# Moving the sort's last turns and the default rows to later items of the first gather stage

## The chip, the cores and the metric

The kernel runs on one core of one Trainium2 chip. The metric is the device time of one execution in microseconds (us). Before the change three executions took 5158.11, 5165.31 and 5167.69 us; the median is 5165.31 us. A further execution, taken with the hardware profiler, took 5164.06 us, of which the span from the first to the last instruction is 5162.2 us. All rows below come from that profiled execution.

## What is computed

The input is a table `x` of 100,000 nodes with 128 features each, and 50,000 edges (`src`, `dst`, sorted by `dst`). Four graph layers follow one another, each added to its input and normalised by row:

```python
edge_index = jnp.stack([src, dst])
x = _layernorm(x + _L0_gnn_ref(x, edge_index, W, att, bias))     # graph attention, softmax over src, 4 heads
x = _layernorm(x + _L1_gnn_ref(x, Wq, Wk, Wv, Wo, edge_index))   # dot-product attention over dst
x = _layernorm(x + _L2_gnn_ref(x, edge_index, W0, b0, W1, b1))   # two graph convolutions
x = _layernorm(x + _L3_gnn_ref(x, edge_attr_3, edge_weight, src, dst, 100000, ...))   # tensor-product messages
return x
```

In the first layer a score is worked out per edge and head, and the softmax runs over all edges with the same `src`. The edges stand in the order of `dst`, so the kernel sorts them by `src` itself:

```python
alpha = _leaky_relu(s_src[row] + s_dst[col])
ex = jnp.exp(alpha - m[row])              # m: segment maximum over row (= src)
out = jax.ops.segment_sum(ex / denom[row] * h[col], col, num_segments=N)
```

A node with no incoming edge has `out = 0`, so its row after the first layer is just the normalised `x + bias`. The kernel writes such "default rows" for all 100,000 nodes beforehand.

## The kernel before, in words

The program is a row of nine stages with a barrier of all engines between two of them. The change lies in the second, `scores_and_sort` (L471), which runs from about 50 us to about 1083 us of the span. Three pieces of work share it.

**The gathers and the scores.** The edges are cut into 98 items of 512 edges (`ITEMS`). For each item GpSimd issues eight indirect DMAs of 64 KB (L534, L536), which fetch the rows of `x` for `dst` and `src` into `xd[u]` and `xs[u]`; there are four such buffers, so GpSimd must not begin item q before TensorE has turned item q-4 and SyncE's store of its `xd` has landed. TensorE turns an item's eight 128x128 blocks (`turn`, L755 and L757) when all eight gathers have landed, ScalarE copies the turned blocks from PSUM to SBUF (`copy`, L787 and L788), TensorE multiplies them by the attention vectors two items later (`score`, L764 and L765), ScalarE takes the scores (`take`, L793), and SyncE stores them (L819) and the gathered rows (L815).

**The sort.** VectorE sorts 65,536 keys, laid out as 128x512, by a network of minima and maxima. Exchanges between partitions need the tile turned, and that is TensorE's work (L778): VectorE raises `records_ready`, TensorE turns the tile into the PSUM tile `flip`, VectorE copies it out. There are 20 such turns. The text calls them T0 to T19. Up to T11 they serve the sort of the keys, T12 and T13 turn the records, T14 and T15 the merge with `dst` (tile `merged`), T16 and T17 a carry over the partitions (tile `ends`), T18 and T19 the way back (`merged`).

**The default rows.** After the sort VectorE, in the same instruction stream, adds the bias to a piece of rows of `x` (L736), measures it (L1382) and works out the scale. ScalarE takes the roots (L798, L800) and applies them (L1433). A piece has 128 x `WIDE` rows. There are four buffers for the loaded piece, two for the finished one. SyncE loads (L823) and stores (L830). The last piece overlaps the one before it, so that the pieces cover the 100,000 rows exactly.

Each engine has one queue and works in order. `pipeline` (L131) writes out an engine's work slot by slot: in slot q a part with lag k works on item q-k. TensorE does, in slot q, the score of item q-2 and then the turn of item q. `TURN_SLOTS` puts the sort's turn n in front of slot `TURN_SLOTS[n]`: TensorE first turns all items below that number, and then stands still until VectorE has the sort's tile ready. ScalarE does in slot q: apply piece q-`BEFORE`-1, root of piece q-`BEFORE`, take item q-2, copy item q-1. SyncE does in slot q: store piece q-`BEFORE`-2, load piece q-`BEFORE`+2, store the scores of item q-3, store `xd` of item q.

Of the kernel before, what the change touches and what calls it, by code (L numbers as in the profile page):

```python
# [49 lines left out]
EPS = 1e-5  # L50
ROW1 = D + 4
ROWA = 8
WIDE = 12
WIDES = -(-N // (P * WIDE))
HALVES = -(-N // (P * 4))
BEFORE = 32
T12_Z = EP + N
NB = 8
MUL = 32
# [2 lines left out]
assert CHUNKS == 4 * ITEMS and EP >= E and N < PAD_ID  # L62


TURN_SLOTS = [9, 9, 11, 11, 13, 13, 15, 15, 17, 17, 19, 19, 21, 22, 24, 25, 27, 27, 29, 31]
SORTED_SLOT = 27


# [62 lines left out]
def pipeline(engine, *parts, first=0, last=None):  # L131
    parts = [(f, lag, more[0] if more else ITEMS) for f, lag, *more in parts]
    latest = max(lag for _, lag, _ in parts)
    last = max(lag + count for _, lag, count in parts) if last is None else last
    whole = min(lag + count for _, lag, count in parts) - 1
    start = max(2 + -(-latest // BUFS), -(-first // BUFS))
    end = min(last, whole) // BUFS

    def slot(t, u):
        for f, lag, count in parts:  # L140
            v = u - lag
            if not isinstance(t, int) or 0 <= BUFS * t + v < count:
                f(t + v // BUFS, v % BUFS)
    if end <= start:
        start = end = last // BUFS
    for q in range(first, min(start * BUFS, last)):
        slot(q // BUFS, q % BUFS)
    if end > start:
        with engine.Fori(start, end) as t:
            for u in range(BUFS):  # L150
                slot(t, u)
    for q in range(max(first, end * BUFS), last):
        slot(q // BUFS, q % BUFS)
# [11 lines left out]
def node_rows(table, t, u, width, count):  # L165


    base = N - P * width if is_item(t, u, count - 1) else t * (BUFS * P * width) + u * (P * width)
    return table[bass.ds(base, P * width), :].rearrange("(p g) d -> p g d", g=width)
# [301 lines left out]
def scores_and_sort(nc, A, T, K):  # L471
    with ExitStack() as ctx:
# [5 lines left out]
        al = [sb(f"al{u}", [P, 4, HEADS]) for u in range(BUFS)]  # L478
        x = [sb(f"x{u}", [P, WIDE, D]) for u in range(BUFS)]
        o = [sb(f"o{u}", [P, WIDE, ROW1]) for u in range(2)]  # L480
        key = [sb(f"key{i}", [P, SORTF]) for i in range(2)]
# [25 lines left out]
        x_loaded, x_used, o_stored, o_zeroed = sems("x_loaded"), sems("x_used"), sems("o_stored"), sem("o_zeroed")  # L507
        sd1 = [sb(f"sd1{u}", [P, WIDE]) for u in range(BUFS)]
        rs1 = [sb(f"rs1{u}", [P, WIDE]) for u in range(BUFS)]
        inverted = sems("inverted")  # L510
        second_root, ratio = sems("second_root"), sems("ratio")
        norm = norm_of(sb, sems, K["quarter_eps2"], x, [tile[:, :, 0:D] for tile in o] * 2, width=WIDE, bufs=2)
        flip = ps("flip", [P, 2, SORTF])
# [236 lines left out]
        def _(pe):  # L750
# [19 lines left out]
            for n, halves in enumerate(turns):  # L770
                upto = TURN_SLOTS[n]
                if upto > place_now:
# [10 lines left out]
        def _(act):  # L783
# [11 lines left out]
            def root(t, u):  # L795
# [5 lines left out]
            act.wait_ge(o_zeroed, 2)  # L801
            pipeline(act, (lambda t, u: norm_apply(norm, act, t, u, o_stored), BEFORE + 1, WIDES), (root, BEFORE, WIDES),
                     (take, 2), (copy, 1))

        @block.sync
        def _(sp):
# [18 lines left out]
            def store_o(t, u):  # L825
# [4 lines left out]
                sp.dma_start(node_rows(T["t12"][EP:EP + N], t, u, WIDE, WIDES), o[u % 2][:]).then_inc(o_stored[u], 16)  # L830
            parts = [(store_o, BEFORE + 2, WIDES), (load_x, BEFORE - 2, WIDES), (store_al, 3), (store_xd, 0)]
            pipeline(sp, *parts, first=0, last=SORTED_SLOT)
# [524 lines left out]
def norm_of(sb, sems, eps, y, o, width=G, root_degree=None, bufs=BUFS, ps=None):  # L1357

    norm = {"y": y, "o": o, "eps": eps, "root_degree": root_degree, "width": width, "bufs": bufs}
    for name, shape in [("stats", [P, width, 6]), ("diff", [P, width]), ("mv", [P, width, 2]), ("sd", [P, width]),
                        ("rs", [P, width]), ("nb", [P, width])]:
        norm[name] = [sb(f"{name}{u}", shape) for u in range(BUFS)]
    norm["sums"], norm["squares"] = [tile[:, :, 0] for tile in norm["mv"]], [tile[:, :, 1] for tile in norm["mv"]]
    norm["var"], norm["odd"], norm["gap"] = norm["squares"], None, norm["diff"]
    norm["links"] = 4
    if ps is not None:
        small = ps("small", [P, BUFS, 10 * width])
        norm["stats"] = [small[:, u, 0:6 * width].rearrange("p (g k) -> p g k", k=6) for u in range(BUFS)]  # L1370
        norm["gap"], norm["sums"], norm["squares"] = [[small[:, u, k * width:(k + 1) * width] for u in range(BUFS)] for k in (6, 7, 8)]
        norm["odd"] = [sb(f"odd{u}", [P, width, 3]) for u in range(BUFS)]
        norm["links"] = 5
        norm["plain"] = [small[:, u, 9 * width:10 * width] for u in range(BUFS)]
    for name in ("stats_ready", "root_ready", "scale_ready", "normed", "chain", "weighted"):
        norm[name] = sems(f"norm_{name}")
    return norm
# [51 lines left out]
def norm_apply(norm, act, t, u, stored, by=16):  # L1429
    act.wait_ge(norm["scale_ready"][u], t + 1)  # L1430
    wait_item(act, stored, t, u, norm["bufs"], by)
    for g in range(norm["width"]):
        ac = act.activation(norm["o"][u][:, g, :], norm["y"][u][:, g, :], ACT.Identity,  # L1433
                            bias=norm["nb"][u][:, g:g + 1], scale=norm["rs"][u][:, g:g + 1])
    ac.then_inc(norm["normed"][u], 1)
# [1046 lines left out]
```

## Time and profile before

| | before |
|---|---|
| runs, us | 5158.11, 5165.31, 5167.69 |
| profiled execution, us | 5164.06 |
| its span, us | 5162.2 |
| GpSimd (POOL) busy | 3661.0 us, 71% |
| VectorE (DVE) busy | 3401.2 us, 66% |
| TensorE (PE) busy | 3180.8 us, 62% |
| ScalarE (ACT) busy | 2870.2 us, 56% |
| DMA moved | 862.51 MB, mean 167 GB/s |

The shares are averages over nine stages. No engine is busy all the time, and what limits a stage is read from the waits inside it. A DMA issued by GpSimd shows as a busy row on POOL (the time to describe the transfer). The issues of SyncE show as rows of SPq, and a transfer's landing shows through whoever waits for it.

### The profile page before, as it was taken

How to read it: one execution, taken by the hardware profiler on the slowest of the kernel's cores; microseconds unless marked ns; L12 is line 12 of the kernel's file. 1: busy time of each engine (PE TensorE's matmuls, PEld its weight loads, DVE VectorE, ACT ScalarE, POOL GpSimd, SP SyncE). 2: the span in 40 equal slices, each digit the busy share in tenths (PEclk: the TensorE clock that was granted, in tenths of full speed). 3: DMA queues.
4: the chain of work that ended last, by engine and by line, in shares of the span. 5: the costliest groups of instructions: out<-in, count | busy, mean ns of one | idle time of the engine just before them, and what ended most of it. 6: DMA issues, size and time to landing. Idle time of an engine off the chain costs nothing. (4 is left out here: it accounts for less than half of the span.)

```text
span 5162.2 us, 72321 instructions
## 1 busy us (share of the span) xinstructions
PE 3180.8 (62%) x15758; PEld 2424.3 (47%) x15758; DVE 3401.2 (66%) x11834; ACT 2870.2 (56%) x7165; POOL 3661.0 (71%) x3635
## 2 busy tenths in 40 slices
PE   3545555536662566256477746766888787777773
PEld 3545555534441444155466644444555465555552
DVE  6587555558887777467499973333677766566664
ACT  0105666638883888358357762333455566666663
POOL 5777777767775777468677717776777677777777
PEclk9555555559986988689689878888556599898987
DMA  2326777868882777446478858887677632222222
GB/s 72 78 71 207 238 240 238 241 129 250 251 250 63 223 228 224 128 149 202 137 200 223 220 158 249 224 226 206 192 210 208 182 77 73 71 73 70 71 73 60
DMA packets 821519, 862.51 MB, mean 167 GB/s; under 512 B 161544, under 2 KB 595309, under 8 KB 820667
## 3 DMA queue, kind: packets, MB, share of 16 engines
q1 hardware_dynamic: 705096, 673.45, 42.5%
q0 software_dynamic: 112896, 179.36, 15.6%
q10 hardware_dynamic: 3314, 7.36, 0.4%
q8 instruction: 72, 1.18, 0.1%
q14 instruction: 141, 1.16, 0.1%
HBM read 494.56 MB, written 370.75 MB: 168 GB/s over the span
## 5 line engine op out<-in xcount | busy, mean ns | idle before, releaser
L1929 POOL DMA_INDIRECT gs_xs<-t_t,kept_idx_b x392 | 369.8, 943 | 229.2 <-issue 118.9
L1035 POOL DMA_INDIRECT t_alpha<-gsm_raw,gsm_edge_idx x392 | 386.2, 985 | 165.8 <-issue 117.7
L2193 POOL DMA_INDIRECT mss_xs<-t_x,kept_idx_a x392 | 388.1, 990 | 144.8 <-issue 117.9
L2185 POOL DMA_INDIRECT out_dram<-mss_o,kept_scat_idx x392 | 395.5, 1009 | 119.4 <-issue 118.5
L534 POOL DMA_INDIRECT sort_xd<-in_x_dram,kept_dst_idx x392 | 380.1, 970 | 140.3 <-issue 118.5
L2049 POOL DMA_INDIRECT gs_xs<-t_z,kept_idx_a x392 | 379.2, 967 | 139.2 <-issue 119.2
L1598 POOL DMA_INDIRECT att_xs<-t_t,kept_idx_a x392 | 371.8, 948 | 134.2 <-issue 116.4
L1025 POOL DMA_INDIRECT gsm_raw<-t_al,kept_idx_b x392 | 378.8, 966 | 124.2 <-issue 118.9
L1227 PE MATMUL gsm_hp<-kept_w,gsm_zT 128*128 128x128 f32 x1568 | 257.8, 314 | 337.1 <-ACT gsm_zT L1093 337.1
L536 POOL DMA_INDIRECT sort_xs<-in_x_dram,kept_src_idx x392 | 379.4, 968 | 119.5 <-issue 118.6
L216 PE MATMUL gs_tp<-kept_ident,gs_xs 128*128 128x128 f32 x784 | 268.2, 361 | 267.8 <-DMA gs_xs<-t_t,kept_idx_b 146.1
L1227 PEld LDWEIGHTS gsm_hp<-kept_w,gsm_zT 128*128 128x128 f32 x1568 | 216.7, 214 | 388.3 <-ACT gsm_zT L1093 388.3
L755 PE MATMUL sort_tpd<-kept_ident,sort_xd 128*128 128x128 f32 x392 | 108.9, 434 | 384.3 <-DMA sort_xs<-in_x_dram,kept_src_idx 384.3
L1433 ACT ACTIVATE gsm_o<-gsm_y,gsm_nb,gsm_rs 128x128 f32<-128x128 f32 x784 | 323.7, 490 | 24.0 <-DVE gsm_nb L1425 23.4
L2006 DVE TENSOR_TENSOR_SCAN gs_sc<-gs_goes,gs_sc,gs_tp 128x512 f32<-128x512 uint8 x98 | 125.4, 1280 | 315.6 <-PE gs_tp L217 315.6
L793 ACT COPY sort_al<-sort_sps 128x16 f32<-128x16 f32 x98 | 16.8, 171 | 549.3 <-PE sort_sps L765 549.1
L216 PEld LDWEIGHTS gs_tp<-kept_ident,gs_xs 128*128 128x128 f32 x784 | 144.5, 184 | 371.4 <-DMA gs_xs<-t_t,kept_idx_b 178.2
L2311 ACT ACTIVATE mss_o<-mss_y,mss_nb,mss_rs 128x128 f32<-128x128 f32 x392 | 161.2, 482 | 280.3 <-DMA out_dram<-mss_o,kept_scat_idx 277.5
L1433 ACT ACTIVATE sort_o<-sort_x,sort_nb,sort_rs 128x128 f32<-128x128 f32 x792 | 312.2, 488 | 0.8 <-DMA t_t<-sort_o 0.8
L1991 ACT ACTIVATE gs_o<-gs_hp,kept_dlast2B 128x128 f32<-128x128 f32 x392 | 112.2, 369 | 312.1 <-PE gs_hp L1976 307.1
L217 PE MATMUL gs_tp<-kept_ident,gs_own 128*128 128x128 f32 x784 | 263.5, 354 | 0.0
L755 PEld LDWEIGHTS sort_tpd<-kept_ident,sort_xd 128*128 128x128 f32 x392 | 73.4, 225 | 391.7 <-DMA sort_xs<-in_x_dram,kept_src_idx 391.7
(556 smaller groups left out, 11061.9 us busy)
## 6 DMA issues: line engine op xcount, KB each, us to landing
t_t<-sort_o SPq DMA_DIRECT2D x66, 792.0 KB
t_x<-gsm_o SPq DMA_DIRECT2D x196, 264.0 KB
sort_x<-in_x_dram SPq DMA_DIRECT2D x66, 768.0 KB
gsm_x<-t_t SPq DMA_DIRECT2D x196, 256.0 KB
t_z<-gsm_z SPq DMA_DIRECT2D x196, 256.0 KB
out_dram<-gsm_o SPq DMA_DIRECT2D x196, 256.0 KB, 3.1
t_t<-l_o SPq DMA_DIRECT2D x49, 528.0 KB, 3.1
att_own<-t_t SPq DMA_DIRECT2D x98, 264.0 KB
```

Of the source, the lines that this page charges most:

```text
L216: pe.matmul(out, lhsT=a, rhs=ident[:], start=True, stop=False, is_transpose=True)
L534: pool.indirect_dma_start(xd[u][:, j, :], None, A["x"], bass.IndirectOffsetOnAxis(K["dst_idx"][:, c:c + 1], 0)).then_inc(gathered[u], 16)
L536: pool.indirect_dma_start(xs[u][:, j, :], None, A["x"], bass.IndirectOffsetOnAxis(K["src_idx"][:, c:c + 1], 0)).then_inc(gathered[u], 16)
L1025: pool.indirect_dma_start(raw[:, c, 0:HEADS], None, T["al"], bass.IndirectOffsetOnAxis(from_idx[:, c:c + 1], 0)).then_inc(gathered[u], 16)
L1035: pool.indirect_dma_start(T["alpha"], bass.IndirectOffsetOnAxis(edge_idx[:, c:c + 1], 0), raw[:, c, :], None).then_inc(scattered[u], 16)
L1227: mm = pe.matmul(hp[u % 2][:, j, :], zT[u][:, j, :], K["w1"][:], start=True, stop=True)
L1433: ac = act.activation(norm["o"][u][:, g, :], norm["y"][u][:, g, :], ACT.Identity, bias=norm["nb"][u][:, g:g + 1], scale=norm["rs"][u][:, g ...
L1598: pool.indirect_dma_start(xs[:, q % RING, j, :], None, T["t12"][0:EP + N], bass.IndirectOffsetOnAxis(K["idx_a"][:, c:c + 1], 0)).then_inc( ...
L1929: pool.indirect_dma_start(xs[u][:, j, :], None, T["t12"], bass.IndirectOffsetOnAxis(K["idx_b"][:, c:c + 1], 0)).then_inc(gathered[u], 16)
L2049: pool.indirect_dma_start(xs[u][:, j, :], None, T["z1"], bass.IndirectOffsetOnAxis(K["idx_a"][:, c:c + 1], 0)).then_inc(gathered[u], 16)
L2185: pool.indirect_dma_start(T["out"], bass.IndirectOffsetOnAxis(K["scat_idx"][:, c:c + 1], 0), o[q % BUFS][:, j, :], None, bounds_check=N - ...
L2193: pool.indirect_dma_start(xs[q % BUFS][:, j, :], None, T["x3"], bass.IndirectOffsetOnAxis(K["idx_a"][:, c:c + 1], 0)).then_inc(gathered[q ...
```

## The change

Three tables or sizes are altered. No instruction is written in another way.

```diff
-WIDE = 12
+WIDE = 13
 WIDES = -(-N // (P * WIDE))
 HALVES = -(-N // (P * 4))
-BEFORE = 32
+BEFORE = 36
...
-TURN_SLOTS = [9, 9, 11, 11, 13, 13, 15, 15, 17, 17, 19, 19, 21, 22, 24, 25, 27, 27, 29, 31]
+TURN_SLOTS = [9, 9, 11, 11, 13, 13, 15, 15, 17, 17, 19, 19, 21, 23, 26, 28, 31, 31, 34, 36]
 SORTED_SLOT = 27
```

T13 to T19 stand in front of slots 23, 26, 28, 31, 31, 34 and 36 in place of 22, 24, 25, 27, 27, 29 and 31. The default rows are cut into 61 pieces of 1664 rows (`WIDES`) in place of 66 of 1536. A piece's load, root, apply and store stand four items later: the first load in slot 34 (30 before), the last store in slot 98 (99 before).

TensorE's queue before, from the turn of item 21 to T16. A name ends in its buffer number, so `sort_xs1` is item 21, `sort_xs2` item 22 and so on; L778 is a turn of the sort; the eight rows of a score and the first half of each turn are left out.

```order
L757 MATMUL sort_tps1<-kept_ident,sort_xs1 128x128 x4
L778 MATMUL sort_flip<-kept_ident,sort_rec0 128x128 x8
...
L757 MATMUL sort_tps0<-kept_ident,sort_xs2 128x128 x4
...
L757 MATMUL sort_tps1<-kept_ident,sort_xs3 128x128 x4
L778 MATMUL sort_flip<-kept_ident,sort_merged0 128x128 x8
...
L757 MATMUL sort_tps0<-kept_ident,sort_xs0 128x128 x4
L778 MATMUL sort_flip<-kept_ident,sort_merged0 128x128 x8
...
L757 MATMUL sort_tps1<-kept_ident,sort_xs1 128x128 x4
...
L757 MATMUL sort_tps0<-kept_ident,sort_xs2 128x128 x4
L778 MATMUL sort_flip<-kept_ident,sort_ends 128x128 x8
```

The same queue now, from the turn of item 22 on.

```order
L757 MATMUL sort_tps0<-kept_ident,sort_xs2 128x128 x4
L778 MATMUL sort_flip<-kept_ident,sort_rec0 128x128 x8
...
L757 MATMUL sort_tps1<-kept_ident,sort_xs3 128x128 x4
...
L757 MATMUL sort_tps0<-kept_ident,sort_xs0 128x128 x4
...
L757 MATMUL sort_tps1<-kept_ident,sort_xs1 128x128 x4
L778 MATMUL sort_flip<-kept_ident,sort_merged0 128x128 x8
...
L757 MATMUL sort_tps0<-kept_ident,sort_xs2 128x128 x4
...
L757 MATMUL sort_tps1<-kept_ident,sort_xs3 128x128 x4
L778 MATMUL sort_flip<-kept_ident,sort_merged0 128x128 x8
```

T14 (the first `merged0`) has item 25 in front of it and no longer item 23, T15 has item 27 and no longer item 24.

ScalarE's queue before, where the default rows enter it (take, copy, copy of one slot, then the roots of piece 0):

```order
L793 COPY sort_al1<-sort_sps 128x16
L787 COPY sort_xdT0<-sort_tpd0 128x512
L788 COPY sort_xsT0<-sort_tps0 128x512
L798 ACTIVATE sort_sd0<-sort_mv0,kept_quarter_eps2 128x12
L800 ACTIVATE sort_sd10<-sort_mv0,kept_eps 128x12
L793 COPY sort_al2<-sort_sps 128x16
L787 COPY sort_xdT1<-sort_tpd1 128x512
L788 COPY sort_xsT1<-sort_tps1 128x512
L1433 ACTIVATE sort_o0<-sort_x0,sort_nb0,sort_rs0 128x128 x12
```

The same rows now, which stand four slots further on in the queue:

```order
L793 COPY sort_al1<-sort_sps 128x16
L787 COPY sort_xdT0<-sort_tpd0 128x512
L788 COPY sort_xsT0<-sort_tps0 128x512
L798 ACTIVATE sort_sd0<-sort_mv0,kept_quarter_eps2 128x13
L800 ACTIVATE sort_sd10<-sort_mv0,kept_eps 128x13
L793 COPY sort_al2<-sort_sps 128x16
L787 COPY sort_xdT1<-sort_tpd1 128x512
L788 COPY sort_xsT1<-sort_tps1 128x512
L1433 ACTIVATE sort_o0<-sort_x0,sort_nb0,sort_rs0 128x128 x13
```

Twelve more rows (four slots of take, copy, copy) stand ahead of the roots of piece 0, and an apply has 13 instructions in place of 12. GpSimd's queue is unchanged. VectorE's differs only in the number and the width of the pieces.

## Rows read from the trace of the kernel before

**Rows 1.** GpSimd's waits, 50 to 1064 us: total us, times, longest.

```profile
POOL sort_xd L534 <- PE sort_tps L757: 21.8, 3, 10.9
```

**Rows 2.** Timeline of POOL: start, us, engine, line, operation, idle before it and releaser.

```profile
304.99 1.17 POOL L536 DMA_INDIRECT sort_xs<-in_x_dram,kept_src_idx  x1 [0.31 <-issue]
...
315.88 1.17 POOL L536 DMA_INDIRECT sort_xs<-in_x_dram,kept_src_idx  x1 [0.30 <-issue]
...
336.62 1.02 POOL L536 DMA_INDIRECT sort_xs<-in_x_dram,kept_src_idx  x1 [0.30 <-issue]
...
368.50 0.94 POOL L536 DMA_INDIRECT sort_xs<-in_x_dram,kept_src_idx  x1 [0.30 <-issue]
380.36 1.28 POOL L534 DMA_INDIRECT sort_xd<-in_x_dram,kept_dst_idx  x1 [10.92 <-PE sort_tps L757]
...
412.27 1.25 POOL L534 DMA_INDIRECT sort_xd<-in_x_dram,kept_dst_idx  x1 [9.84 <-PE sort_tps L757]
```

**Rows 3.** Timeline of PE: T13 to T16, an item's turn, T18, T19.

```profile
290.38 1.97 PE L778 MATMUL sort_flip<-kept_ident,sort_rec 128*128 128x128 f32 x8 [12.88 <-DVEq L599]
...
321.28 1.97 PE L778 MATMUL sort_flip<-kept_ident,sort_merged 128*128 128x128 f32 x8 [18.90 <-DVEq L665]
...
338.14 1.97 PE L778 MATMUL sort_flip<-kept_ident,sort_merged 128*128 128x128 f32 x8 [9.87 <-DVEq L665]
...
369.53 1.12 PE L778 MATMUL sort_flip<-kept_ident,sort_ends 128*128 128x128 f32 x4 [19.40 <-DVEq L700]
...
378.53 1.06 PE L757 MATMUL sort_tps<-kept_ident,sort_xs 128*128 128x128 f32 x4
...
404.51 1.97 PE L778 MATMUL sort_flip<-kept_ident,sort_merged 128*128 128x128 f32 x8 [19.91 <-DVEq L665]
...
427.31 1.97 PE L778 MATMUL sort_flip<-kept_ident,sort_merged 128*128 128x128 f32 x8 [10.81 <-DVEq L665]
```

**Rows 4.** SyncE's queue: the store of item 24's gathered rows.

```profile
307.72 0.33 SPq L815 DMA_DIRECT2D t_xdst<-sort_xd  x1
```

**Rows 5.** Timeline of VectorE: last instruction of the sort, first of the default rows.

```profile
432.76 0.43 DVE L732 TENSOR_SCALAR sort_part<-sort_moved 128x512 f32<-128x512 f32 x1
433.10 1.75 DVE L736 TENSOR_TENSOR sort_x<-sort_x,sort_shift 128x1536 f32<-128x1536 f32 x1
434.89 2.42 DVE L1382 BATCH_NORM_STATS2 sort_stats<-sort_x 128x6 f32<-128x128 f32 x12
```

**Rows 6.** GpSimd's groups, 380-402.4, then 500-1063 us: busy us, mean ns, idle.

```profile
L534 POOL DMA_INDIRECT sort_xd<-in_x_dram,kept_dst_idx x8 | 9.3, 1163 | 13.1 <-PE sort_tps L757 10.9 <-issue 2.1
L536 POOL DMA_INDIRECT sort_xs<-in_x_dram,kept_src_idx x8 | 8.2, 1024 | 2.4 <-issue 2.1 <-PE sort_tps L757 0.3
...
L534 POOL DMA_INDIRECT sort_xd<-in_x_dram,kept_dst_idx x226 | 213.3, 944 | 68.9 <-issue 68.9
```

**Rows 7.** Stretches: length, PE, PEld, DVE, ACT, POOL busy, PEclk, DMA share, GB/s.

```profile
369.00:436.00 67.00, 32.95 (x154) 31.75 (x154) 57.86 (x92) 5.75 (x15) 36.09 (x34) 0.50 0.32 88
500.00:1063.00 563.00, 294.10 (x1366) 289.15 (x1364) 315.66 (x1242) 353.11 (x963) 425.55 (x451) 0.50 0.80 239
...
445.00:463.00 18.00, 15.74 (x72) 14.83 (x72) 16.30 (x66) 17.94 (x50) 13.65 (x15) 0.50 1.03 306
463.00:480.00 17.00, 9.27 (x43) 8.69 (x41) 13.51 (x49) 15.59 (x44) 12.77 (x14) 0.50 1.03 317
```

**Rows 8.** DMA issues, 500 to 1063 us: count, KB each.

```profile
t_t<-sort_o SPq DMA_DIRECT2D x56, 792.0 KB
sort_x<-in_x_dram SPq DMA_DIRECT2D x55, 768.0 KB
```

**Rows 9.** VectorE's waits, 500 to 1063 us.

```profile
DVE sort_rs L744 <- DMA t_t<-sort_o: 209.4, 56, 5.3
```

**Rows 10.** Timeline at the stage's end: the last gather, the last scores taken.

```profile
1063.04 0.94 POOL L536 DMA_INDIRECT sort_xs<-in_x_dram,kept_src_idx  x1 [0.31 <-issue]
...
1077.55 0.17 ACT L793 COPY sort_al<-sort_sps 128x16 f32<-128x16 f32 x1 [3.66 <-PE sort_sps L765]
```

## Prediction, made before the changed kernel ran

> **What bounds the kernel now.** The page gives no engine that is busy throughout, so I read the stage that the change touches, in this order: stretches, GpSimd's waits, the timelines of GpSimd and TensorE side by side, the DMA views. The reader is to see three things.
>
> First, the stage goes at GpSimd's pace. From 500 to 1063 us it issues 451 gathers, one per 563/451 = 1.248 us, 9.99 us per item, and its waits there are the 0.3 us between two gathers alone [rows 6, 7]. The last gather is issued at 1063.98; what follows up to 1083 us (its landing, its turn, two scores, the store) is a fixed tail [rows 10]. A microsecond that GpSimd loses is a microsecond of the kernel.
>
> Second, GpSimd stands still only here: three times for a turn of TensorE four items back, 21.8 us in all [rows 1], the two large ones 10.92 and 9.84 us [rows 2]. Each count holds the ordinary 0.30 us, so 21.8 - 0.9 = 20.9 us are lost. The stall at 380.36 ends when TensorE finishes the turn of item 27 at 378.53 + 1.06 = 379.59 [rows 3].
>
> Third, why TensorE was late: it waited 12.88, 18.90, 9.87, 19.40, 19.91 and 10.81 us for VectorE's sort in front of T13, T14, T15, T16, T18 and T19 [rows 3], while landed items lay behind these waits in its queue. The busy time tells the same: from 369 to 436 us GpSimd is busy 36.09 of 67 us (54%), against 76% later [rows 7].
>
> **The change part by part.** *The turns.* I recompute when TensorE reaches each of them, with no stall of GpSimd. An item lands 1.6 us after its last gather: item 24 ends at 304.99 + 1.17 = 306.16, and its store is issued at 307.72, as soon as it has landed [rows 2, 4]. Its turn takes two rows like the one at 378.53, 2.0 us together [rows 3].
>
> - T13 is reached one item (about 10.7 us) later than at 290.38 - 12.88 = 277.5, at about 288.4; VectorE is ready at 290.3. It doesn't move.
> - T14: item 25 ends at 317.05 [rows 2], is turned by 317.05 + 1.6 + 2.0 = 320.7; T14 was at 321.28 [rows 3]. It doesn't move, by 0.6 us.
> - T15: item 27 ends at 337.64, is turned by 341.2, and T15 was at 338.14: VectorE waits 3.1 us more.
> - T16: item 30 ends at 369.44, is turned by 373.0. VectorE is ready at 369.5 + 3.1 = 372.6, so T16 is 3.5 us late in total.
> - T18 and T19: at 11.2 us per item (below) items 33 and 35 are turned by 406.6 and 429.0; VectorE is ready at 404.5 + 3.5 = 408.0 and 427.3 + 3.5 = 430.8. No more delay.
>
> TensorE's waits for the sort shrink to about 2 us each. GpSimd's limit is four items, about 40 us of work less the landing and the turn, so none of its stalls is left: gain 20.9 us. What is late next is VectorE: the sort ends 3.5 us later, at 433.2 + 3.5 = 436.7 [rows 5], and T15 and T16 become waits of VectorE for TensorE. Nobody waits for these 3.5 us except the default rows.
>
> *What the recovered time costs.* GpSimd's gathers are dearer beside the sort. From 380 to 402.4 us they take 1163 and 1024 ns in turn, an item 4 x (1.163 + 1.024) + 8 x 0.30 = 11.15 us; beside the default rows a gather takes 944 ns and an item 9.99 us [rows 6]. In 20.9 us more of issuing beside the sort GpSimd gets only 9.99/11.15 of the later pace: 20.9 x 0.104 = 2.2 us back. The sort's 3.5 us more cost 0.4 us by the same share. Bounds: no slowing at all (0), and every gather as dear as the dearest row, 1.28 us at 380.36 [rows 2]: 12.6 us per item, 21% of 24.4 us, 5.1 us. I take the mean of sixteen gathers of this very code, 2.6 us.
>
> The Trainium skill, "SBUF — State Buffer", section "Who interferes with whom", says that a VectorE instruction with two SBUF inputs holds off only a GpSimd instruction that reads SBUF, and infers that the descriptors of a DMA need only the write side. By that a gather would lose nothing beside the sort's exchanges and the gain would be the whole 20.9 us. The rows show 1.09 us in the mean there against 0.94, so I go by the rows.
>
> *The default rows.* Per item the queues move eight gathers of 64 KB (128 rows of 512 bytes), the 256 KB of `xd` back, and 768 and 792 KB [rows 8], 2328 KB or 2.384 MB; by 9.99 us that is the 239 GB/s of [rows 7]. With 13 in place of 12 the two large ones are 832 and 858 KB, so 2458 KB or 2.517 MB, 252 GB/s at the same pace. The cover for that is in the catch-up after the stalls: at 306 and 317 GB/s and a DMA share of 1.03, GpSimd issued 15 gathers in 18 us and 14 in 17, its full pace [rows 7]. Per piece VectorE gets (1.75 + 2.42)/12 = 0.35 us more [rows 5], ScalarE one L1433 more, which I put at 0.4, and the transfers 133 KB, at 306 GB/s 0.4; the loop through the two finished buffers has 209.4/56 = 3.7 us to spare per item, VectorE's wait for a store [rows 9]. Price 0.
>
> *The start of the rows.* In slot 36 ScalarE's root of piece 0 stands ahead of the copy of item 35, and waits for VectorE's measuring: 13/12 of the two rows of [rows 5], 4.5 us, and under 1 us of short instructions after the sort, so at about 442 us, when GpSimd is in item 36 or 37. TensorE's score 35 and turn 37 hang on that copy. GpSimd needs turn 37 for item 41, which it begins at about 476 us. With 6 to 7 us for copy, score and turn the measuring may come as late as 469, the sort may end as late as 464; it ends at 436.7. The cover is 27 us. The catch-up burst goes, since the slots now run in step with the gathers. The last piece is stored in slot 98, one earlier than now, so the rows do not take over the end.
>
> **Sum.** 20.9 - 2.2 - 0.4 = 18.3 us, against the profiled 5164.06 (span 5162.2 and 1.9 around it): 5145.8. The median of the runs lies 1.3 us above the profiled one, so 5147 us. With the bounds of the slower gathers, 15.8 to 20.9 us, it is 5144 to 5149.5; the last gather's landing (3.5 us, where item 24's took 1.6) may come 2 us sooner or later. The later stages begin after a barrier and do the same work.
>
> **The rivals.** *Slower: the DMA queues set the pace.* If 239 GB/s were what they yield in this mix, an item of 2.517 MB would take 10.53 us, 0.54 more, over 61 items 33 us; less 18.3 this is 15 us slower, 5180. It costs all of the gain from 9.99 + 18.3/61 = 10.29 us per item, that is with a ceiling below 245 GB/s. For it speaks that the share is 0.80 already, and that the 317 may draw on loads queued up; against it that GpSimd kept its pace through 35 us at a share of 1.03 [rows 7].
>
> *Half: the stall moves.* T14 has 0.6 us to spare. If the items land later beside the sort than item 24 did, T14 to T19 slip in turn, and each slip puts exchanges beside more gathers; together with dearer gathers and one item's worth of waiting in the start of the rows, about 9 us remain: 5156. Against it: the 27 us of cover.
>
> *Nothing: the end is not GpSimd's.* If the rows or a later stage gave the time back, 5165. For it speaks that 79% of the kernel lies behind this stage and that three runs scatter over 9.6 us; against it the barrier, and the tail that starts from the last gather [rows 10].
>
> **Chances.** Forecast 0.79, half 0.09, nothing 0.07, slower 0.05. A measurement of this kernel tells some 0.2% (10.3 us) from no change, a line at 5155. Faster: the forecast and a third of the half case, 0.82. Within 0.2%: the rest of that and nothing, 0.13. Slower: 0.05. The range is 5136 to 5160: the forecast with its bounds, the scatter of a median and the half case; outside stay nothing, slower and some 0.05 more.
>
> **What the profile would show.** GpSimd's waits for L757 gone, or under 2 us in all; TensorE's wait before T13 to T19 at 0 to 4 us each; VectorE waiting 3 us more for TensorE at T15 and about 0.4 more at T16; the first L736 at 436 to 438 us and 1.90 us long; from 500 us on 9.99 us per item, DMA share 0.83 to 0.86 and about 252 GB/s; the last gather at about 1045.7 us. I am wrong in the mechanism if GpSimd waits for an L757 or a landed store anywhere, and in the size if an item takes over 10.1 us beside the rows or over 11.5 us beside the sort.

## The result

The changed kernel takes 5143.27 us (median of five, 5141.33 to 5146.84), the kernel before it 5166.28 us in the same rounds: ratio 0.9957, 95% interval 0.9946 to 0.9968, so 17 to 28 us faster. Forecast was 5147 us, in a range of 5136 to 5160. On two more occasions its ratio was 0.9962 (0.9948 to 0.9976) and 0.9967 (0.9956 to 0.9977).

The profiled execution of the changed kernel took 5146.84 us. GpSimd's waits from 50 to 1064 us (total us, times, longest), the answer to [rows 1]:

```profile
POOL sort_xs L536 <- issue: 118.9, 390, 0.3
POOL sort_xd L534 <- issue: 118.8, 390, 0.3
POOL gsm_part L1018 <- POOLq L93: 18.6, 1, 18.6
```

No wait for TensorE is left; the third row (L93) is the barrier at the stage's end. TensorE's queue, the answer to [rows 3] (T13, T14, T15, the first of the two `ends` turns, T18, T19):

```profile
289.22 1.97 PE L778 MATMUL sort_flip<-kept_ident,sort_rec 128*128 128x128 f32 x8 [1.88 <-DVEq L599]
...
320.11 1.97 PE L778 MATMUL sort_flip<-kept_ident,sort_merged 128*128 128x128 f32 x8 [0.72 <-DVEq L665]
...
339.92 1.91 PE L778 MATMUL sort_flip<-kept_ident,sort_merged 128*128 128x128 f32 x8
...
371.26 1.11 PE L778 MATMUL sort_flip<-kept_ident,sort_ends 128*128 128x128 f32 x4 [0.30 <-DVEq L700]
...
406.61 1.97 PE L778 MATMUL sort_flip<-kept_ident,sort_merged 128*128 128x128 f32 x8 [4.08 <-DVEq L665]
...
429.42 1.97 PE L778 MATMUL sort_flip<-kept_ident,sort_merged 128*128 128x128 f32 x8 [4.63 <-DVEq L665]
```

Waits of 10 to 20 us have become waits of 0 to 4.6 us, and T15 finds VectorE waiting: the row has no idle time before it. This execution begins the sort some 1.2 us sooner than the one before (T13 at 289.22 and not 290.38), so the runs are compared from T13 on. The first default row, the last gather, and the first instruction of the next stage, answers to [rows 5, 10]:

```profile
435.20 1.88 DVE L736 TENSOR_TENSOR sort_x<-sort_x,sort_shift 128x1664 f32<-128x1664 f32 x1
...
1040.78 0.94 POOL L536 DMA_INDIRECT sort_xs<-in_x_dram,kept_src_idx  x1 [0.30 <-issue]
...
1060.31 0.13 POOL L1018 IOTA gsm_part<- 128x1 int32 x1 [18.59 <-POOLq L93]
```

From T13 to the end of the last gather it was 1063.98 - 290.38 = 773.6 us, and is 1041.72 - 289.22 = 752.5 us: 21.1 us. The kernel before began the next stage, 19.16 us after its last gather, with this row:

```profile
1083.14 0.13 POOL L1018 IOTA gsm_part<- 128x1 int32 x1 [19.16 <-POOLq L93]
```

The stretches, answers to [rows 7]:

```profile
369.00:436.00 67.00, 38.29 (x176) 36.42 (x176) 57.80 (x89) 5.76 (x15) 52.07 (x50) 0.50 0.48 117
445.00:463.00 18.00, 11.37 (x52) 10.79 (x52) 15.20 (x63) 17.04 (x49) 13.53 (x15) 0.50 0.81 253
...
500.00:1045.00 545.00, 280.85 (x1303) 276.07 (x1304) 316.61 (x1221) 361.63 (x973) 409.63 (x434) 0.50 0.81 248
```

GpSimd is busy 52.07 us where it was 36.09, with 50 gathers in place of 34, and the burst after the sort (306 GB/s at a share of 1.03) has become 253 GB/s at 0.81, the level of the rest.

### The profile page after: what moved, and what is told of

Its sections match the earlier page's. It is cut to its first block and busy times, and to the rows that moved or that the text cites. A ratio compares the mean times of both kernels' runs of the same rounds, so it can differ in the third digit from the quotient of the medians.

```text
span 5144.9 us, 72170 instructions
## 1 busy us (share of the span) xinstructions
PE 3166.0 (62%) x15758; PEld 2414.5 (47%) x15758; DVE 3394.4 (66%) x11785; ACT 2871.6 (56%) x7156; POOL 3664.3 (71%) x3635
## 5 line engine op out<-in xcount | busy, mean ns | idle before, releaser
L216 PEld LDWEIGHTS gs_tp<-kept_ident,gs_xs 128*128 128x128 f32 x784 | 148.0, 189 | 364.6 <-DMA gs_xs<-t_t,kept_idx_b 173.9
L793 ACT COPY sort_al<-sort_sps 128x16 f32<-128x16 f32 x98 | 16.9, 172 | 495.9 <-PE sort_sps L765 495.9
```

The lines of the kernel that those rows point to most:

```text
L216: pe.matmul(out, lhsT=a, rhs=ident[:], start=True, stop=False, is_transpose=True)
```

## Experiments

All ratios are against the kernel before, run in the same rounds. "T13 to the last gather" is taken from each run's own profile; it is far steadier than the whole time. The changed kernel gave 752.5, 753.0 and 753.9 us in three profiles; the kernel before gave 773.6 us in its one. Differences of a microsecond or so between two single profiles say nothing.

**The rows alone.** The changed kernel with the old turns:

```diff
-TURN_SLOTS = [..., 21, 23, 26, 28, 31, 31, 34, 36]
+TURN_SLOTS = [..., 21, 22, 24, 25, 27, 27, 29, 31]
```

> The default rows as changed (61 pieces of 1664 rows, four items later), the sort's turns in their old slots (21, 22, 24, 25, 27, 27, 29, 31). If the gain comes from GpSimd's stalls alone: the three stalls for L757 are back with 20.9 us in sum, and the time is that of the kernel before, 5166 us, ratio 1.000. If the rows' wider pieces or their later start brought some of it, the time lies between, 5150 to 5160. If the wider pieces cost something that the gain hid, it is above 5170.

Measured: 5162.06 us, ratio 0.9998 (0.9988 to 1.0007). The two long stalls are back to within 0.02 us; here GpSimd's waits and two rows of its timeline:

```profile
POOL sort_xd L534 <- PE sort_tps L757: 21.7, 3, 10.9
...
380.31 1.29 POOL L534 DMA_INDIRECT sort_xd<-in_x_dram,kept_dst_idx  x1 [10.90 <-PE sort_tps L757]
412.21 1.25 POOL L534 DMA_INDIRECT sort_xd<-in_x_dram,kept_dst_idx  x1 [9.83 <-PE sort_tps L757]
```

T13 to the last gather takes 1065.23 - 290.25 = 775.0 us, against 773.6 before. The wider pieces and their later start by themselves bring nothing that could be told from zero.

**T16 to T19 alone.** T13 to T15 in their old slots:

```diff
-TURN_SLOTS = [..., 21, 23, 26, 28, 31, 31, 34, 36]
+TURN_SLOTS = [..., 21, 22, 24, 25, 31, 31, 34, 36]
```

> The changed kernel with T13, T14 and T15 back in their old slots (22, 24, 25), T16 to T19 in the new ones (31, 31, 34, 36). Theory: TensorE catches up with the landed items between T15 and T16, item 25 is turned by about 345 us while GpSimd needs that at 348, so no stall arises and the time is that of the changed kernel, 5143 us. Rival (the whole lag of the sort's turns adds up, T13 to T15 matter too): stalls of 5 to 12 us at items 29 to 31, 5150 to 5156.

Measured: 5148.11 us, ratio 0.9969 (0.9956 to 0.9981), and no stall; T13 to the last gather takes 755.2 us, 1.3 to 2.7 more than in the changed kernel's profiles. Since the median lay between the theories, it ran again beside the changed kernel.

> T13 to T15 in their old slots, T16 to T19 in the new ones, now beside the changed kernel on one chip. If the first three moves carry nothing, the two agree within 2 us; if they carry a part of the gain, this one is 4 to 7 us slower, without a stall of GpSimd to show for it, through dearer gathers between T13 and T16.

> The changed kernel once more, as the neighbour of the two before it: 20 to 23 us below the kernel before.

Measured: 5139.58 us, ratio 0.9959 (0.9945 to 0.9972), beside 5144.23 us, 0.9967 (0.9956 to 0.9977), for the changed kernel. The whole times can't be told apart, their intervals overlap. In the stage, T13 to the last gather is 1043.24 - 289.43 = 753.8 us against 1043.32 - 289.40 = 753.9. With 755.2 and 753.8 in its two profiles, T13 to T15 bring at most 1 to 2 us of the 21, and perhaps nothing. After T15 TensorE catches up in time: in the first of the two, item 25 is turned by 346.04 us, and GpSimd begins item 29 at 349.92.

**T13 to T15 alone.** T16 to T19 near their old slots (T16 and T17 can't stand ahead of T15, which is now at 28, so they are one slot later than before; T18 and T19 have their old slots):

```diff
-TURN_SLOTS = [..., 21, 23, 26, 28, 31, 31, 34, 36]
+TURN_SLOTS = [..., 21, 23, 26, 28, 28, 28, 29, 31]
```

> The changed kernel with T13 to T15 in the new slots (23, 26, 28) and T16 to T19 near their old ones (28, 28, 29, 31). Theory: stalls of about 3 us at item 32 and 21 us at item 33, in sum 20 to 25 us, so none of the gain is left: 5163 to 5168 us. Rival: the first three carry a share of the gain, 5150 to 5158.

Measured: 5166.71 us, ratio 1.0004 (0.9995 to 1.0014). GpSimd's waits in total and the two long ones in its timeline, then TensorE's row for T18:

```profile
POOL sort_xd L534 <- PE sort_tps L757: 26.6, 3, 20.9
...
384.20 1.43 POOL L534 DMA_INDIRECT sort_xd<-in_x_dram,kept_dst_idx  x1 [4.65 <-PE sort_tps L757]
416.25 1.25 POOL L534 DMA_INDIRECT sort_xd<-in_x_dram,kept_dst_idx  x1 [20.95 <-PE sort_tps L757]
...
408.49 1.97 PE L778 MATMUL sort_flip<-kept_ident,sort_merged 128*128 128x128 f32 x8 [25.07 <-DVEq L665]
```

26.6 us of stall where the kernel before has 21.8: three turns moved without the other four make it no faster.

Which of the four stood behind which stall shows in the kernel before, from the order of TensorE's queue. T16 and T17 stood ahead of the turn of item 27, whose buffers GpSimd waited 10.92 us for. T18 stood ahead of the turn of item 29 (9.84 us), and T19 ahead of that of item 31, the third and small stall:

```profile
435.07 0.94 POOL L534 DMA_INDIRECT sort_xd<-in_x_dram,kept_dst_idx  x1 [1.01 <-PE sort_tps L757]
```

No run moved one of the four alone.

**Pieces of 1536 rows.** The new turns and start with the old width:

```diff
-WIDE = 13
+WIDE = 12
```

> The changed kernel with pieces of 1536 rows as before, so 66 pieces, the last stored in slot 103 in place of 98. Theory: GpSimd's stalls stay away and the last gather comes at the same time as in the changed kernel, but five slots of default rows are left behind it, at some 5 to 6 us each (the pace without gathers is set by VectorE and ScalarE): stage end 18 to 24 us later, 5161 to 5167 us. Rival (the rows' work behind the last gather hides beside the last scores and stores): 5143 to 5148.

Measured: 5160.67 us, ratio 0.9999 (0.9989 to 1.0008). From T13 to the last gather it takes 752.5 us like the changed kernel. But GpSimd then waits 40.1 us for the barrier in place of 18.6:

```profile
1039.73 0.94 POOL L536 DMA_INDIRECT sort_xs<-in_x_dram,kept_src_idx  x1 [0.30 <-issue]
1080.73 0.13 POOL L1018 IOTA gsm_part<- 128x1 int32 x1 [40.06 <-POOLq L93]
...
1052.95 4.74 ACT L1433 ACTIVATE sort_o<-sort_x,sort_nb,sort_rs 128x128 f32<-128x128 f32 x12
1058.38 4.72 ACT L1433 ACTIVATE sort_o<-sort_x,sort_nb,sort_rs 128x128 f32<-128x128 f32 x12 [0.25 <-DVE sort_nb L1425]
1064.44 4.72 ACT L1433 ACTIVATE sort_o<-sort_x,sort_nb,sort_rs 128x128 f32<-128x128 f32 x12 [0.30 <-DVE sort_nb L1425]
1070.51 4.72 ACT L1433 ACTIVATE sort_o<-sort_x,sort_nb,sort_rs 128x128 f32<-128x128 f32 x12 [0.31 <-DVE sort_nb L1425]
```

The last pieces run behind the last gather at 5.4 to 6.1 us each. GpSimd's wait grows by 40.1 - 18.6 = 21.5 us, all of the gain. The width is worth nothing itself and yet the change needs it: the rows follow the sort on VectorE, so here they were started four items later together with the turns, and then 66 pieces no longer fit.

**Pieces of 2048 rows.** The rival by which the DMA queues set the pace, pushed further:

```diff
-WIDE = 13
+WIDE = 16
```

> The changed kernel with pieces of 2048 rows (49 pieces, the last stored in slot 86): 1.02 MB in and 1.05 MB out per item, 292 GB/s at GpSimd's full pace. Theory: GpSimd keeps 9.99 us per item, the landings only get later, time as the changed kernel within 2 us (the last slots have no rows, so 0 to 3 us less is possible). Rival (the DMA queues yield little more than 250 GB/s in this mix): an item takes 2.91 MB / 250 GB/s = 11.7 us for 49 items, 60 to 80 us slower.

Measured: 5145.52 us, ratio 0.9959 (0.9944 to 0.9975), beside 5145.98 us for the changed kernel. The stretch from 500 to 860 us in this kernel and then in the changed one on the same chip:

```profile
500.00:860.00 360.00, 186.31 (x864) 183.18 (x864) 251.29 (x937) 284.23 (x756) 272.16 (x289) 0.50 0.90 292
```

```profile
500.00:860.00 360.00, 185.85 (x863) 182.69 (x863) 213.96 (x823) 239.36 (x646) 272.23 (x289) 0.50 0.83 252
```

289 gathers in 360 us in both, at 292 and at 252 GB/s. The rival, 60 to 80 us slower, is ruled out.

**The sort 20 us longer.**

```diff
             dve.tensor_scalar(part[:], moved[:], -1.0, None, ALU.add).then_inc(place_known, 1)
+            for _ in range(29):
+                link(dve.tensor_copy(sign[:], flip[:, 1, :]))
```

> The changed kernel with 29 further copies of 0.69 us on VectorE between the end of the sort and the first default row, 20 us in all (a scratch tile, results unchanged). Theory: the start of the rows has 27 us of cover, GpSimd does not stall, time equal to the changed kernel within 1 us. Rival (the rows' start is what limits next): 5 to 20 us slower than the changed kernel, with GpSimd waiting for L757 near 470 to 490 us.

Measured: 5144.16 us, ratio 0.9956 (0.9941 to 0.9972), T13 to the last gather 752.4 us. The first default row starts at 457.02, and TensorE stands still, but GpSimd doesn't. L759 is the changed kernel's L757, here the turns of items 36 and 37; the 0.30 us in GpSimd's row are its ordinary pause between two gathers:

```profile
436.14 1.06 PE L759 MATMUL sort_tps<-kept_ident,sort_xs 128*128 128x128 f32 x4
...
468.38 1.06 PE L759 MATMUL sort_tps<-kept_ident,sort_xs 128*128 128x128 f32 x4
...
469.73 0.94 POOL L536 DMA_INDIRECT sort_xs<-in_x_dram,kept_src_idx  x1 [0.30 <-PE sort_tps L759]
```

The 31 us between the two turns cost nothing. Item 37 is turned by 469.44 us, and GpSimd begins item 41, which needs its buffer, at 473.47, 4.0 us later. So the cover holds for these 20 us, and an estimate of all of it from these two times is 24 to 25 us; the prediction had 27.

**What makes the gathers dearer beside the way back.** The way back's four instructions per exchange read a PSUM tile as second input. The kernel thus leaves out the real exchange, and its output is wrong; only its times are used:

```diff
-                link(dve.tensor_tensor(d, a[:, :, :, 1], a[:, :, :, 0], ALU.subtract))
-                link(dve.tensor_tensor(d, d, s, ALU.mult))
-                dve.tensor_tensor(o[:, :, :, 0], a[:, :, :, 0], d, ALU.add)
-                link(dve.tensor_tensor(o[:, :, :, 1], a[:, :, :, 1], d, ALU.subtract))
+                f = flip[:, 0, :].rearrange("p (r b j) -> p r b j", r=2, j=step)
+                link(dve.tensor_tensor(d, a[:, :, :, 1], f, ALU.subtract))
+                link(dve.tensor_tensor(d, d, f, ALU.mult))
+                dve.tensor_tensor(o[:, :, :, 0], a[:, :, :, 0], f, ALU.add)
+                link(dve.tensor_tensor(o[:, :, :, 1], a[:, :, :, 1], f, ALU.subtract))
```

> The changed kernel with the four instructions of each exchange on the way back (T16 to T19) taking their second input from the PSUM tile flip in place of an SBUF tile; the places of the sort that follow are replaced by a ramp, so the attention's edges are wrong from there on. If the second SBUF input is what makes the gathers dearer, the items issued beside the way back (377 to 430 us) take 9.99 us in place of 11.1, and the last gather comes about 5 us sooner after T13 than 752.5. If it is VectorE's load as such, 11.1 us stays.

Measured: 5143.12 us in a single execution, T13 to the last gather 749.5 us, 3.0 to 4.4 below the changed kernel. GpSimd's groups by line from 382 to 427 us (busy us, mean ns), first here, then in the changed kernel:

```profile
L534 POOL DMA_INDIRECT sort_xd<-in_x_dram,kept_dst_idx x19 | 17.9, 945 | 5.8 <-issue 5.8
L536 POOL DMA_INDIRECT sort_xs<-in_x_dram,kept_src_idx x18 | 17.0, 943 | 5.5 <-issue 5.5
```

```profile
L536 POOL DMA_INDIRECT sort_xs<-in_x_dram,kept_src_idx x17 | 18.0, 1057 | 5.2 <-issue 5.2
L534 POOL DMA_INDIRECT sort_xd<-in_x_dram,kept_dst_idx x16 | 17.6, 1098 | 4.9 <-issue 4.9
```

VectorE's instructions stay as long and as dense (the first of the four takes 687 ns in the mean against 692), and the gathers fall to the 944 ns of [rows 6]. Beside the way back it is the second SBUF input and not VectorE's load.

That is no rule for all of VectorE's work. These rows of the changed kernel put VectorE and GpSimd side by side. First a gather beside three instructions with one input, of 128x1024 elements; then two beside instructions with two SBUF inputs:

```profile
361.95 0.69 DVE L688 TENSOR_SCALAR sort_is_dst<-sort_is_dst 128x1024 f32<-128x1024 int32 x1
362.34 1.15 POOL L534 DMA_INDIRECT sort_xd<-in_x_dram,kept_dst_idx  x1 [0.30 <-issue]
362.68 0.69 DVE L689 TENSOR_SCALAR sort_mint<-sort_mint 128x1024 int32<-128x1024 int32 x1
363.41 0.69 DVE L690 TENSOR_SCALAR sort_ident<-sort_mint 128x1024 f32<-128x1024 int32 x1
...
378.94 1.28 DVE L715 TENSOR_TENSOR sort_seen<-sort_merged,sort_ident 128x1024 f32<-128x1024 f32 x1
378.96 0.94 POOL L536 DMA_INDIRECT sort_xs<-in_x_dram,kept_src_idx  x1 [0.30 <-issue]
380.21 0.94 POOL L534 DMA_INDIRECT sort_xd<-in_x_dram,kept_dst_idx  x1 [0.30 <-issue]
380.25 1.22 DVE L716 TENSOR_TENSOR sort_merged<-sort_merged,sort_seen 128x1024 f32<-128x1024 f32 x1
```

One input, and the gather is dearer by 0.21 us; two SBUF inputs, and here it isn't dearer at all. But in the third profile of the changed kernel a gather beside L715 and L716, begun 0.75 us after L715 and not 0.02 us after it, takes 1.29 us:

```profile
379.41 1.23 DVE L715 TENSOR_TENSOR sort_seen<-sort_merged,sort_ident 128x1024 f32<-128x1024 f32 x1
380.16 1.29 POOL L536 DMA_INDIRECT sort_xs<-in_x_dram,kept_src_idx  x1 [0.30 <-issue]
380.67 1.22 DVE L716 TENSOR_TENSOR sort_merged<-sort_merged,sort_seen 128x1024 f32<-128x1024 f32 x1
```

So how the two engines' instructions fall together in time seems to matter as well. No run varies that alone, and it stays open.

**Two steps further.** First each item's score one slot earlier:

```diff
-            parts = [(score, 2), (turn, 0)]
+            parts = [(score, 1), (turn, 0)]
...
-                     (take, 2), (copy, 1))
+                     (take, 1), (copy, 0))
...
-            parts = [(store_o, BEFORE + 2, WIDES), (load_x, BEFORE - 2, WIDES), (store_al, 3), (store_xd, 0)]
+            parts = [(store_o, BEFORE + 2, WIDES), (load_x, BEFORE - 2, WIDES), (store_al, 2), (store_xd, 0)]
```

> The changed kernel with each item's score one slot earlier (TensorE scores item q-1 in slot q, ScalarE takes and copies one slot earlier, SyncE stores the scores one slot earlier). Theory: GpSimd's pace stays, and of the two scores that follow the last gather (3.3 us each at the lower clock) one is done while that gather is on its way, so the stage ends 3 to 5 us earlier than in the changed kernel. Rival: ScalarE now copies item q in slot q and stands waiting for its turn with a default row's apply behind it, the rows fall back and the stage ends at the same time or up to 5 us later.

> The changed kernel itself, beside the next three on one chip. 22 us below the kernel before (ratio 0.9955 to 0.996); no wait of GpSimd for L757; the last gather about 752.5 us after T13.

Measured: 5142.59 us, ratio 0.9958 (0.9945 to 0.9972), beside 5145.98 us, 0.9962, for the changed kernel. GpSimd's wait for the barrier falls from 19.3 to 15.7 us: one score is finished before the last item has landed, and the last scores are taken 5.8 us after the second half of that item's turn began (1052.07 against 1046.23), in the changed kernel 9.1 us (1054.88 against 1045.77). Then the sort's last row stored in slot 60 and no longer behind everything:

```diff
-            pipeline(sp, *parts, first=SORTED_SLOT)
+            pipeline(sp, *parts, first=SORTED_SLOT, last=60)
             sp.wait_ge(place_known, 1)
             sp.dma_start(T["sorted"][2]..., part[:]).then_inc(stored, 16)
+            pipeline(sp, *parts, first=60)
```

> The score one slot earlier, as in the run before, and the store of the sort's last row moved from behind the stage's last score to slot 60. Theory: the stage then ends with the landing of the last scores' store, 0 to 3 us earlier than with the late store, 4 to 7 us below the changed kernel in all. Rival: the two last stores land together anyway, nothing more than the 3.6 us of the earlier score.

Measured: 5137.62 us, ratio 0.9954 (0.9940 to 0.9967), beside 5144.23 us, 0.9967, for the changed kernel. From T13 to the next stage's first instruction it is 1058.35 - 289.41 = 768.9 us against 772.2; the score alone gave 768.1 against 772.3. So the earlier score saves 3 to 4 us of the stage. With the early store GpSimd's last wait is 14.7 us and not 15.7, but it is 3.6 us below its neighbour's in both cases (18.2 and 19.3 us), and the stage as a whole didn't get shorter. Nothing speaks for a worth of the early store; the rival, nothing more than the earlier score, fits better. In the whole time neither can be told from the changed kernel with certainty.

## Why the prediction was right, point by point

**The place.** GpSimd's stalls were the price and they went, all three; with the turns back they returned to within 0.1 us. T16 to T19 carry the gain, T13 to T15 at most 1 to 2 us of it.

**The turns.** T13 and T14 didn't move, as worked out; T14's wait is 0.72 us where 0.6 was left. The waits in front of T18 and T19, forecast at 0 to 4 us, are 4.08 and 4.63. T15 came 339.92 - 320.11 = 19.8 us after T14, before 16.9, so 2.9 us late (3.1 forecast). T16 came no later than that: 371.26 - 339.92 = 31.3 us, before 31.4, where 0.4 us more was forecast, and TensorE stood ready 0.30 us before VectorE. GpSimd had got through these items a little faster than the rows before suggested. The sort ended 3.3 us late, counted from T13, for the forecast 3.5. That this came out so near is in part luck: the last 0.4 us arose in front of T18 (406.61 - 371.26 = 35.35 us after T16, before 34.98) and not at T16.

**The term that was mis-sized** is what the recovered time costs: 2.6 us forecast. Between T13 and the end of the last gather the 596 gathers recorded are busy 571.0 us, and were 571.2 us before. In this profile it cost nothing, so the gain in the stage is 21.1 us and not 18.3. The two other profiles of the changed kernel, with 753.0 and 753.9 us, leave 20.6 and 19.7 us of gain, that is a cost of 0.3 and 1.2 us; and the kernel before may scatter as much (773.6, or 775.0 with the rows alone). So the term is between nothing and some 1 us, and 2.6 was too much.

The step that failed took the mean of sixteen gathers beside the densest exchanges for all of the recovered time. The first stall ran from 369.4 to 380.4 us. In the changed kernel the eight gathers from 372.72 on take 9.99 us, as beside the default rows; the next four groups of eight, beside the way back, take 11.0 to 11.1. So only the second stall was filled at the dearer rate, which is worth about 1 us (an estimate: 9.8 us at 11%).

The Trainium skill, "SBUF — State Buffer", section "Who interferes with whom", has it that a VectorE instruction with two SBUF inputs contends with a GpSimd instruction that reads SBUF. The gathers here take their index column from SBUF, and beside the way back the PSUM experiment, 944 against 1077 ns, agrees; beside L715 and L716 one profile shows it (1.29 us) and another does not (0.94 us). The Trainium skill's further inference in that section, that the descriptors need only the write side and so a VectorE instruction of this kind doesn't hold them up, the 1077 ns speak against.

**The rows.** Price 0 forecast; in the changed kernel's second profile it is 289 gathers in 360 us from 500 to 860 us, at 252 GB/s and a share of 0.83, as forecast. The start had its cover.

**The rest.** The stage ended 1083.14 - 1060.31 = 22.8 us sooner, of which 1.2 us arose before T13 and 0.6 us behind the last gather; the change explains neither. The last gather ended at 1041.7 us where 1045.7 was forecast: 1.2 us of that are the earlier start, 2.8 the term above. The seven stages behind took 4079 us before, 4085 in the changed kernel's profile, and 4074 to 4086 in the other profiles of this study, with the same work. That is scatter, as wide as half the gain. It also makes a good match out of two misses: the profiled execution took 5146.84 us, 1.0 above the 5145.8 forecast for it, since 4.5 us more than forecast were gained in this stage and 5.5 were lost behind it. That closeness is luck; the mechanism is not. Where single runs differ by less than some 10 us, only the stage tells.

## What to carry to other kernels

Where an in-order engine serves both a steady stream and a chain that makes it wait, place the chain's steps behind all stream items that can be there by then: the chain loses an item's turn (3 us here), the stream loses none of its buffers. Find the steps that matter by the four-buffer limit of the stream, not by the length of their waits: T14's 18.9 us cost nothing, while T18's 19.9 us stood ahead of a turn that GpSimd waited 9.84 us for. And follow a shift through to the other end of the stage, since later rows in the old width took back all 21 us behind the last gather.

## What the runs showed of the hardware

A gather issued by GpSimd takes 944 ns beside the way back's instructions when their second input lies in PSUM, and 1057 to 1098 ns in the mean when both inputs are in SBUF. But it took 1.15 us beside one-input instructions on 128x1024 elements, and beside two longer instructions with both inputs in SBUF 0.94 us in one profile and 1.29 us in another. The DMA queues carried 292 GB/s in this mix, at a share of 0.90, without slowing GpSimd's issue; the items' landings were not later than at 252 GB/s in any way that TensorE's waits show (173.9 us in 36 turns against 174.2).
